# FP4 rounding in a two-layer transformer kernel: threshold counting in place of magic-number rounding

## What was changed

The old code rounded the scaled value with sign to the three step sizes of the grid by adding and subtracting large constants, squared it, and chose between the roundings with two masks and two predicated copies. The new code takes the absolute value on ScalarE, compares it with the seven midpoints, each compare scaled by that step's increment, sums the seven results, and restores the sign with a mask, a negation and one predicated copy. It does so both in the weight preparation (where the square was on ScalarE already) and in the layer (where the square was on VectorE). The part of the layer:

```diff
+QMID = (0.25, 0.75, 1.25, 1.75, 2.5, 3.5, 5.0)
+QINC = (0.5, 0.5, 0.5, 0.5, 1.0, 1.0, 2.0)
...
-            b.rw("vector", lambda v: v.tensor_tensor(
-                out=u16[:, 0:W], in0=v16[:, 0:W], in1=v16[:, 0:W], op=ALU.mult),
+            b.rw("scalar", lambda s: s.activation(
+                out=u16[:, 0:W], in_=v16[:, 0:W], func=AF.Abs),
                 reads=[s_v16], writes=[s_u16])
             b.rw("vector", lambda v: v.tensor_scalar(
-                out=qb6[:, 0:W], in0=v16[:, 0:W], scalar1=M05, scalar2=M05,
-                op0=ALU.add, op1=ALU.subtract), reads=[s_v16], writes=[s_qb6])
+                out=qb6[:, 0:W], in0=u16[:, 0:W], scalar1=QMID[0], scalar2=QINC[0],
+                op0=ALU.is_gt, op1=ALU.mult), reads=[s_u16], writes=[s_qb6])
+            for i in range(1, 7):
+                b.rw("vector", lambda v, i=i: v.tensor_scalar(
+                    out=qm6[:, 0:W], in0=u16[:, 0:W], scalar1=QMID[i], scalar2=QINC[i],
+                    op0=ALU.is_gt, op1=ALU.mult), reads=[s_u16], writes=[s_qm6])
+                b.rw("vector", lambda v: v.tensor_tensor(
+                    out=qb6[:, 0:W], in0=qb6[:, 0:W], in1=qm6[:, 0:W], op=ALU.add),
+                    reads=[s_qb6, s_qm6], writes=[s_qb6])
+            b.rw("vector", lambda v: v.tensor_single_scalar(
+                out=mk6[:, 0:W], in_=v16[:, 0:W], scalar=0.0, op=ALU.is_lt),
+                reads=[s_v16], writes=[s_mk6])
             b.rw("vector", lambda v: v.tensor_scalar(
-                out=qm6[:, 0:W], in0=v16[:, 0:W], scalar1=M1, scalar2=M1,
-                op0=ALU.add, op1=ALU.subtract), reads=[s_v16], writes=[s_qm6])
-            b.rw("vector", lambda v: v.tensor_single_scalar(
-                out=mk6[:, 0:W], in_=u16[:, 0:W], scalar=4.0, op=ALU.is_gt),
-                reads=[s_u16], writes=[s_mk6])
-            b.rw("vector", lambda v: v.copy_predicated(
-                out=qb6[:, 0:W], mask=mk6[:, 0:W], data=qm6[:, 0:W]),
-                reads=[s_mk6, s_qm6], writes=[s_qb6])
-            b.rw("vector", lambda v: v.tensor_scalar(
-                out=qm6[:, 0:W], in0=v16[:, 0:W], scalar1=M2, scalar2=M2,
-                op0=ALU.add, op1=ALU.subtract), reads=[s_v16], writes=[s_qm6])
-            b.rw("vector", lambda v: v.tensor_single_scalar(
-                out=mk6[:, 0:W], in_=u16[:, 0:W], scalar=16.0, op=ALU.is_gt),
-                reads=[s_u16], writes=[s_mk6])
+                out=qm6[:, 0:W], in0=qb6[:, 0:W], scalar1=-1.0, scalar2=0.0,
+                op0=ALU.mult, op1=ALU.add), reads=[s_qb6], writes=[s_qm6])
             b.rw("vector", lambda v: v.copy_predicated(
                 out=qb6[:, 0:W], mask=mk6[:, 0:W], data=qm6[:, 0:W]),
                 reads=[s_mk6, s_qm6], writes=[s_qb6])
```

More of the change, by code:

```diff
@@ L758, in quant_tile @@
                 reads=[s_rscl, s_src], writes=[s_v32])
-            b.rw("scalar", lambda s: s.activation(out=u32[:, 0:width], in_=v32[:, 0:width], func=AF.Square),
+            b.rw("scalar", lambda s: s.activation(out=u32[:, 0:width], in_=v32[:, 0:width], func=AF.Abs),
                 reads=[s_v32], writes=[s_u32])
             b.rw("vector", lambda v: v.tensor_scalar(
-                out=qb[:, 0:width], in0=v32[:, 0:width], scalar1=M05, scalar2=M05,
-                op0=ALU.add, op1=ALU.subtract), reads=[s_v32], writes=[s_qb])
@@ L764, in quant_tile @@
-            b.rw("vector", lambda v: v.tensor_scalar(
-                out=qm[:, 0:width], in0=v32[:, 0:width], scalar1=M1, scalar2=M1,
-                op0=ALU.add, op1=ALU.subtract), reads=[s_v32], writes=[s_qm])
-            b.rw("vector", lambda v: v.tensor_single_scalar(
-                out=mk[:, 0:width], in_=u32[:, 0:width], scalar=4.0, op=ALU.is_gt),
-                reads=[s_u32], writes=[s_mk])
-            b.rw("vector", lambda v: v.copy_predicated(
-                out=qb[:, 0:width], mask=mk[:, 0:width], data=qm[:, 0:width]),
-                reads=[s_mk, s_qm], writes=[s_qb])
@@ L773, in quant_tile @@
-            b.rw("vector", lambda v: v.tensor_scalar(
-                out=qm[:, 0:width], in0=v32[:, 0:width], scalar1=M2, scalar2=M2,
-                op0=ALU.add, op1=ALU.subtract), reads=[s_v32], writes=[s_qm])
-            b.rw("vector", lambda v: v.tensor_single_scalar(
-                out=mk[:, 0:width], in_=u32[:, 0:width], scalar=16.0, op=ALU.is_gt),
-                reads=[s_u32], writes=[s_mk])
+                out=qb[:, 0:width], in0=u32[:, 0:width], scalar1=QMID[0], scalar2=QINC[0],
@@ new lines, in quant_tile @@
+                op0=ALU.is_gt, op1=ALU.mult), reads=[s_u32], writes=[s_qb])
+            for i in range(1, 7):
+                b.rw("vector", lambda v, i=i: v.tensor_scalar(
+                    out=qm[:, 0:width], in0=u32[:, 0:width], scalar1=QMID[i], scalar2=QINC[i],
+                    op0=ALU.is_gt, op1=ALU.mult), reads=[s_u32], writes=[s_qm])
+                b.rw("vector", lambda v: v.tensor_tensor(
+                    out=qb[:, 0:width], in0=qb[:, 0:width], in1=qm[:, 0:width], op=ALU.add),
+                    reads=[s_qb, s_qm], writes=[s_qb])
@@ L779, in quant_tile @@
+            b.rw("vector", lambda v: v.tensor_single_scalar(
+                out=mk[:, 0:width], in_=v32[:, 0:width], scalar=0.0, op=ALU.is_lt),
+                reads=[s_v32], writes=[s_mk])
+            b.rw("vector", lambda v: v.tensor_scalar(
+                out=qm[:, 0:width], in0=qb[:, 0:width], scalar1=-1.0, scalar2=0.0,
+                op0=ALU.mult, op1=ALU.add), reads=[s_qb], writes=[s_qm])
             b.rw("vector", lambda v: v.copy_predicated(
```

## What the kernel has to compute

```python
_GRID = jnp.array([0.0, 0.5, 1.0, 1.5, 2.0, 3.0, 4.0, 6.0])
_MID = jnp.array([0.25, 0.75, 1.25, 1.75, 2.5, 3.5, 5.0])

def fp4_quant_dequant(x):            # blocks of 16 along the last dim
    xb = x.reshape(shape[:-1] + (shape[-1] // BLOCK, BLOCK))
    scale = jnp.max(jnp.abs(xb), axis=-1, keepdims=True) / 6.0
    scale = jnp.maximum(scale, jnp.float32(1e-12))
    xn = xb / scale
    idx = jnp.searchsorted(_MID, jnp.abs(xn))
    q = _GRID[idx] * jnp.sign(xn) * scale
    return q.reshape(shape)

def fp4_linear(x, w):
    return jnp.einsum('bsk,nk->bsn', fp4_quant_dequant(x), fp4_quant_dequant(w))

gate = fp4_linear(x, w_gate)         # w_gate, w_up: 2816 x 1024
y = fp4_linear(x, w_up)
h = jax.nn.silu(gate) * y
return fp4_linear(h, w_down)         # w_down: 1024 x 2816
```

## Baseline

| | us |
|---|---|
| median of 2 runs (11842.84 to 11853.1) | 11847.97 |
| the profiled execution's own time | 11889.28 |
| its span, slowest core | 11887.4 |
| TensorE busy with matmuls | 5598.4 (47%) |
| VectorE busy | 5508.7 (46%) |
| ScalarE busy | 2543.1 (21%) |
| GpSimd busy | 772.8 (7%) |

### Its profile

The page is one execution under the profiler, slowest core; times in us unless marked ns, Lnnn a source line. Parts: engine busy times, 40 slices in busy tenths (PEclk is TensorE's granted clock), DMA queues, the critical chain, the costliest instruction groups (busy, mean ns, idle before and its releaser), DMA issues.

```text
span 11887.4 us, 101924 instructions; the slowest of 8 cores (11839.3 to 11887.4 us)
## 1 busy us (share of the span) xinstructions
PE 5598.4 (47%) x20952; PEld 2113.6 (18%) x20952; DVE 5508.7 (46%) x10372; ACT 2543.1 (21%) x7476; POOL 772.8 (7%) x1315
## 2 busy tenths in 40 slices
PE   0424444444241001266666664674444466666663
PEld 0101111111110000022222221221111122222221
DVE  3444444444645555655555555232222655555551
ACT  0213333333221111111111110232333111111110
POOL 1000000000001222100000000000000000000001
PEclk9985566555555555577777766776666666666665
DMA  1010000000000111111111211000000121111122
GB/s 58 1 43 1 1 1 1 1 1 1 1 0 32 43 46 48 36 59 59 59 59 59 62 59 35 21 1 27 1 1 1 39 60 59 59 59 59 59 59 76
DMA packets 366990, 398.86 MB, mean 34 GB/s; under 512 B 37873, under 2 KB 324593, under 8 KB 365372
## 3 DMA queue, kind: packets, MB, share of 16 engines
q1 hardware_dynamic: 225596, 282.66, 7.5%
q0 software_dynamic: 39424, 63.52, 1.8%
q10 hardware_dynamic: 101376, 46.18, 1.4%
HBM read 358.13 MB, written 34.08 MB: 33 GB/s over the span
## 4 chain that ended last, share of the span: by engine, by line
PE 32%; DVE 24%; issue 17%; DMA 14%; ACT 10%; DVEq 1%; POOL 1%; ACTq 1%; POOLq 0%; SPq 0%; PEldq 0%
DMA f_wdr_q<-wdq 7%; PE pa L940 5%; PE pa L986 5%; PE pa L935 5%; PE pa L557 2%; DVE f_v_q L862 1%; DVE f_mxs_q L851 1%; PE pa L1057 1%; ACT l_out L1164 1%; DMA wdq<-wq_tst 1%; DMA wuq<-wq_tst 1%; DMA wgq<-wq_tst 1%; DVE f_qb_q L877 1%; DVE f_qb_q L886 1%; PE pa L1076 1%
## 5 line engine op out<-in xcount | busy, mean ns | idle before, releaser
L986 PE MATMUL pa<-f_wdr_q,f_hqT_q 128*128 128x512 bf16 x2816 | 1086.2, 533 | 703.5 <-DMA f_wdr_q<-wdq 695.6
L940 PE MATMUL pa<-f_wu_q,f_xqfm_q 128*128 128x512 bf16 (+1 forms) x3072 | 866.9, 439 | 422.3 <-DVE f_h_q L947 422.3
L935 PE MATMUL pa<-f_wg_q,f_xqfm_q 128*128 128x512 bf16 (+1 forms) x3072 | 895.6, 450 | 16.6 <-ACT f_xqfm_q L918 12.1
L94 POOL DMA_DIRECT2D f_wdr_q<-wdq x704 | 396.3, 563 | 6469.9 <-PE pa L986 4150.2
L947 DVE TENSOR_TENSOR f_h_q<-f_h_q,pa 128x512 f32<-128x512 f32 (+1 forms) x384 | 246.5, 642 | 883.5 <-PE pa L940 591.0
L994 DVE SCALAR_TENSOR_TENSOR stream<-pa,stream 128x512 bf16<-128x512 f32 x128 | 79.5, 684 | 1175.6 <-PE pa L986 1175.6
L944 ACT ACTIVATE f_h_q<-pa 128x512 f32<-128x512 f32 (+1 forms) x384 | 215.6, 561 | 1734.6 <-DVE f_h_q L947 902.8
L986 PEld LDWEIGHTS pa<-f_wdr_q,f_hqT_q 128*128 128x128 bf16 x2816 | 285.3, 117 | 1497.6 <-issue 1448.9
L940 PEld LDWEIGHTS pa<-f_wu_q,f_xqfm_q 128*128 128x128 bf16 x3072 | 348.1, 115 | 892.8 <-issue 802.9
L962 PE MATMUL pt<-ident,f_hqs_q 128*128 128x128 bf16 x1408 | 327.6, 244 | 311.9 <-ACT f_hqT_q L965 150.9
L918 ACT COPY f_xqfm_q<-pt 128x128 bf16<-128x128 bf16 x512 | 135.7, 265 | 1539.5 <-PE pt L915 1509.3
(11 more groups left out here) (242 smaller groups left out, 10405.9 us busy)
## 6 DMA issues: line engine op xcount, KB each, us to landing
f_wg_q<-wgq SPq DMA_DIRECT2D x80, 1024.0 KB
f_wu_q<-wuq SPq DMA_DIRECT2D x80, 1024.0 KB
f_wdr_q<-wdq POOLq DMA_DIRECT2D x704, 64.0 KB, 2.1
f_wdr_q<-wdq ACTq DMA_DIRECT2D x704, 64.0 KB, 1.8
stage<-x SPq DMA_DIRECT2D x32, 512.0 KB
out<-stage SPq DMA_DIRECT2D x32, 512.0 KB
wq_st<-f_wg SPq DMA_DIRECT2D x22, 512.0 KB
wq_st<-f_wu SPq DMA_DIRECT2D x22, 512.0 KB
```

Of the source, the lines that this page charges most:

```text
L94: self.ops[qeng].append(lambda e, o=out, i=in_, s=sem: e.dma_start(out=o, in_=i).then_inc(s, 16))
L935: b.rw("tensor", lambda e, c=c, tt=tt, w=w, pw=pw, pg=pg: e.matmul(out=pa[pg][:, 0:w], lhsT=xq_fm[:, c, tt * 128:(tt + 1) * 128], rhs=wg_c ...
L940: b.rw("tensor", lambda e, c=c, tt=tt, w=w, pw=pw, pu=pu: e.matmul(out=pa[pu][:, 0:w], lhsT=xq_fm[:, c, tt * 128:(tt + 1) * 128], rhs=wu_c ...
L986: b.rw("tensor", lambda e, cc=cc, tt=tt, sl=sl: e.matmul(out=pa[tt][:], lhsT=hqT[:, tt, cc], rhs=wdr[:, sl], start=(cc == 0), stop=(cc == ...
```

## Expected

VectorE was taken to set the pace in the layer's gate/up loop. Chunks 740 and 75 us, openings 35, group ends 390 and weight preparation 500 made 1740 us, plus some 60 for the clock: 13,650 us, range 13,350 to 14,050.

## Timing with the edit

Change in run time: +14.7%.

The kernel with threshold counting took 13,618.94 us (median of 11 runs, 13,598.1 to 13,665.76) beside 11,876.53 us for the kernel before on the same chip (median of 10 runs). The ratio is 1.1473, with a 95% interval of 1.1447 to 1.1499: slower by 1742 us.

The account below looks back on a forecast made before the run.

Parts of the forecast that it names:

- TensorE's clock: Longer waits may keep TensorE at its lower clock: some 60 us more, on top of the 1740 us sum.
- the weight preparation: Serial ScalarE pass, VectorE work and transposes: about 7.8 us more for 44 tiles, 19 for 8 wider ones, 500 us.
- the wait at the group's end: Next input's second-half ScalarE pass, queued before the down-weight loads, delays them about 28 us, 14 times: 390 us.
- the last chunks of half width: Layer's 16 last half-width chunks: longer VectorE quantization, all exposed, 75 us in total.
- The chunk loop: Gate/up loop of the layer: VectorE's quantization 9.2 us longer, all exposed, 740 us over 80 full chunks.
- the openings: Quantization of the two opening inputs in the layer: longer VectorE work, all exposed, 35 us.
- The rates: VectorE compares take 0.6 to 0.8 us, the rounding pass's 16-bit rate; at the mask's 1.22 us, 400 us more.
- The other side: TensorE at half clock sets the chunk's pace, loads arrive early, most hidden: 12,080 us; faster 0.01, within 2% 0.02.

## Review

### Why the prediction was right

The prediction was slower by about 15%, 13,650 us; measured were 13,619 us, 14.7% over the kernel before. Its sum was 1740 us, and 60 more for TensorE's clock; 1742 us were measured. That the sum came within 2 us is in part luck. By the two traces, which differ by 1719.5 us, the weight preparation was put 44 us too high and the wait at the group's end some 20 too high, the last chunks of half width 55 too low, and the parts that the sum left out became about 22 us shorter. The chunk loop and the openings were met within 10 us. The misses are small beside the terms, and they cancel.

**The main cause.** VectorE's quantization of a 2048-column chunk takes 9.11 us longer (21.98 us from scaled value to rescaling, 12.87 before). Seven compares of 0.69 us, six adds of 1.23, a negation and a wait of 2.11 us for ScalarE replace a square of 1.23 us, three rounding passes of 0.69, a mask of 1.22 and a predicated copy of 2.3. By their own times that is about 8.2 us more; the rest are the gaps of some 0.1 us that VectorE leaves before a pass that needs the one in front of it. In the gate/up loop that time lies on the path that sets the pace: TensorE's next product needs an accumulator that VectorE empties only when it is through with the quantization. The 80 chunk cycles grew by 746.9 us, 9.34 each, the largest share of the loss; the preparation has 456 us and the wait at the group's end some 370. With three compare-and-add pairs taken out of the chunks' quantization, 6.39 us of VectorE work, a chunk's cycle fell by 6.56 us and the kernel by 614 us; that part of the rounding is left out there. VectorE's time in the loop is thus the kernel's time, one for one.

**The rates were read rightly.** The step that decided the size was that a compare writing bf16 would run at the rate of the old rounding pass, 0.69 us, not at the 1.22 us of the old compare into a uint8 mask; it took 694 ns. The Trainium skill, "VectorE: DVE Perf Modes", section "The perf-mode tier table", has 693 ns for a bf16 `tensor_scalar` and 1224 ns for a bf16 `tensor_tensor` at 2048 columns; this case's 694 ns (f16 in, bf16 out) and 1225 ns agree. The wait for ScalarE's pass over 2048 columns, estimated at 2.1 us, was 2.11. In its list for the old code, put at 10.5 us in all, the prediction named two of the three rounding passes; the total was right all the same (12.87 less the scaled value's own 2.29 us is 10.58).

**The queue at the group's end.** The prediction said that the absolute value of the next input's second half, ahead of the down-weight loads in ScalarE's program, would delay the down products by 28 us in 14 groups, 390 us. TensorE's wait there went from 13.05 to 39.07 us. With that absolute value alone moved to VectorE, and VectorE's work on the input as long as before (28.04 us a half for 27.90), the wait was 12.46 us and 362 us came back. So some 360 us of the loss are a matter of order in one queue. The trace of the changed kernel has 26.6 us for each of the 14 groups, 370 us, when the 8.2 us that the last chunk itself grew by are taken off.

**Where a term was off.** The half-width last chunks were put at 75 us, 4.7 each. In the last group of each run, which has no input quantization behind it, that part grew by 7.9 and 8.6 us (16.3 to 24.2 and 16.9 to 25.5). The prediction took half of a full chunk's growth. It counted ScalarE's pass so, but not that the pass stands behind ScalarE's 16 copies of the transposed chunk before. The timeline of the changed kernel on core 1, ScalarE and VectorE in the last chunk, shows it:

```profile
11106.12 0.62 ACT L963 COPY f_hqT_q<-pt 128x128 bf16<-128x128 bf16 x2 [0.20 <-PE pt L960]
11106.63 1.06 ACT L865 ACTIVATE f_u_q<-f_v_q 128x1024 f16<-128x1024 f16 x1
...
11103.30 1.23 DVE L862 TENSOR_TENSOR f_v_q<-f_rscls_q,f_h_q 128x1024 f16<-128x1024 f32 x1
11107.80 0.43 DVE L868 TENSOR_SCALAR f_qb_q<-f_u_q 128x1024 bf16<-128x1024 f16 x1 [3.27 <-ACT f_u_q L865]
```

The scaled value is there at 11104.53, ScalarE comes to it at 11106.63, and VectorE waits 3.27 us for a pass of 1.06 us (3.27 to 3.66 in the 16 groups). Had ScalarE been free, the wait would have been some 1.3 us, by the 2.11 us for a pass of 1.91 in a full chunk (estimate). So the queue explains about 2 of the 3.5 us that were missing in each group. Most of the rest is that passes of half the width take more than half the time: a compare and an add took 1.33 us at 1024 columns and 2.13 at 2048. No run took either apart. Over 16 groups that is about 55 us more than forecast (8.2 less 4.7, times 16).

**The weight preparation** was put at 500 us and grew by 456.2. The chain of ScalarE's pass, VectorE's work, transposes and stores is serial, as forecast: from ScalarE's release to the transposes 14.0 us passed where it was 6.4. From the first transposes of the 44 small tiles to their last, 43 steps, there were 813.5 us before and 1135.2 after: 7.5 us more a tile (7.8 forecast). From the first to the last reduction of the 8 wide tiles, 7 steps, there were 320.1 and 431.8 us: 16 us more a tile (19 forecast). Both terms were somewhat too high. Changed alone, the preparation lasted 1656 us in its trace, 442 more than before, and the kernel's time rose by 399 us (313 to 452).

**The clock** was given 60 us, for TensorE kept at its lower clock by longer waits. The traces show no such loss: over the layer's two runs on core 1 the granted clock was 0.70 and 0.66 before, 0.68 and 0.68 after, and TensorE's matmuls were busy for 1558 and 1615 us before, 1533 and 1538 after. The chunk cycle grew by 0.23 us more than VectorE's work did, about 18 us in all, and what that is isn't shown.

**The other side** would have been that TensorE at half clock sets the chunk's pace and the loads come early. Neither held: TensorE waited 12.56 us for VectorE in a chunk of the changed kernel, and still 6.11 us with three pairs taken out, and at the group's end it waited 39.07 us for the loads, against 13.05 in the kernel before.

### What to carry to other kernels

When an elementwise chain is rewritten, count its passes at the rate of each one's operand and result types, and take the sum from the timeline between two fixed instructions; in a loop whose pace that engine sets, the sum comes back one for one (here 9.34 us a cycle for 9.11 us of work). Before a pass is moved to another engine, look at what stands behind it in that engine's program: a pass that waits for a neighbour holds up every later instruction there, transfers to be issued among them (23.52 us of standing for a pass of 1.91 us), and what stands ahead of it delays the pass itself. Here such a place in a queue cost about 360 us of 1742.

### What the runs showed of the hardware that was not expected

- A short pass on ScalarE behind queued copies cost VectorE three times its own length (3.27 us of waiting for 1.06 us), where a free ScalarE cost 2.11 us for 1.91.
- ScalarE's absolute value took 1.06 us at 1024 columns of f16 and 1.91 us at 2048: 0.83 ns a column, though the data have 16 bits. The Trainium skill, "ScalarE: Activation LUTs", section "ACT is a hardware spline evaluator", states 0.833 ns an element for fp32 and bf16 alike; these rows agree, and for f16.
- On VectorE a pass that needs the result of the one before it started about 0.2 us later than one that doesn't. In the changed kernel's chunk a compare started 0.09 us before the end of the compare in front of it (11036.99 and 0.69 us long, then 11037.59), and the add that needs the second compare 0.11 us after its end (11038.39). The prediction's 1.3 us for a dependent add of 1.23 has this in it.
- The layer with unchanged code ran 2452 and 2478 us at granted clocks of 0.70 and 0.66 in one profile, and 2411 and 2412 us at 0.75 in another, so 40 to 70 us of a stage can come and go without a change in its code.
